# Convolution taps over the carried tokens: one GpSimd sum per head and one small VectorE add per projection, in place of three small VectorE taps

### What does this kernel compute?

```python
mixed = hidden_states @ W_qkv
z = (hidden_states @ W_z).reshape(Bb, Ll, HV, DV)
b = hidden_states @ W_b
a = hidden_states @ W_a
x = jnp.transpose(mixed, (0, 2, 1))
x = jnp.pad(x, ((0, 0), (0, 0), (KCONV - 1, 0)))
y = jax.lax.conv_general_dilated(x, conv_w[:, None, :], (1,), 'VALID', feature_group_count=CONV_DIM, dimension_numbers=('NCH', 'OIH', 'NCH'))
mixed = _silu(jnp.transpose(y, (0, 2, 1)))
q, k, v = jnp.split(mixed, [KEY_DIM, 2 * KEY_DIM], axis=-1)
...
def step(S, inp):
    qt, kt, vt, gt, bt = inp
    S = S * jnp.exp(gt)[..., None, None]
    kv_mem = jnp.einsum('bhk,bhkv->bhv', kt, S)
    delta = (vt - kv_mem) * bt[..., None]
    S = S + kt[..., None] * delta[:, :, None, :]
    o = jnp.einsum('bhk,bhkv->bhv', qt, S)
    return (S, o)
_, oT = jax.lax.scan(step, S0, (qT, kT, vT, gT, bT))
```

### What was edited?

The products of the carried tokens with their weights no longer run on VectorE. Once per head, behind the second spread of decays of the PRE half in its list, GpSimd makes three small products over all four projections (3, 2 and 1 tokens of each) and adds them into `carry` with two additions that wait for each other. In the OWN half VectorE adds the 3 columns of `carry` to the first 3 of the block with one `tensor_tensor`, ahead of the three taps over the bank. ScalarE waits for the sum of the head before, where it waited for the convolution, before it writes `tail` again.

```diff
@@ -104,7 +104,7 @@
     "gpsimd": parts("""
         L_key0/1:1 F_key0/1:1 B_kk/0:1 B_round/0:1 O_gate/0:1 S_0/1:1 O_sum/0:1 F_key1/1:1 A_r0/1:1 A_r1/1:1 W_0/1:1
         L_key1/1:1 W_1/1:1 B_x4/0:1 S_1/1:1 L_key0/0:0 D_1/1:1 W_2/1:1 B_kk/1:1 B_round/1:1 O_gate/1:1 W_3/1:1
-        F_key0/0:0 A_r0/0:0 O_sum/1:1 S_0/0:0 L_key1/0:0 W_z/1:1 F_key1/0:0 S_1/0:0 B_x4/1:1 D_1/0:0
+        F_key0/0:0 A_r0/0:0 O_sum/1:1 S_0/0:0 A_carry/0:0 L_key1/0:0 W_z/1:1 F_key1/0:0 S_1/0:0 B_x4/1:1 D_1/0:0
     """),
 }
 ROUNDS = HK + 2 + max(lag for order in ORDER.values() for _, _, lag in order)
@@ -483,6 +483,8 @@
 
 
         tail = sb("tail", [P, PROJ, TAIL], F32)
+        tail_tap = sb("tail_tap", [P, TAIL - 1, PROJ, TAIL], F32)
+        carry = sb("carry", [P, PROJ, TAIL], F32)
         conv = sb("conv", [P, 2, COLS], F32)
         silu = sb("silu", [P, 2, COLS], F32)
         squares = sb("squares", [P, CH, P], BF16)
@@ -532,7 +534,7 @@
 
         proj_done = [sem(f"proj_done{j}") for j in range(PROJ)]
         conv_started = [sem(f"conv_started{j}") for j in range(PROJ)]
-        tap_done = sem("tap_done")
+        tap_done, tail_tapped, carry_ready = sem("tap_done"), sem("tail_tapped"), sem("carry_ready")
         conv_done = [sem(f"conv_done{j}") for j in range(PROJ)]
         tanh_done = [sem(f"tanh_done{j}") for j in range(PROJ)]
         silu_done = [sem(f"silu_done{j}") for j in range(PROJ)]
@@ -921,7 +923,7 @@
                         last = copy(conv[:, j % 2], bank[:], ACT.Copy, scale=conv_w[:, g // KINDS, tap:tap + 1])
                     if g % KINDS == PRE:
 
-                        wait(act, conv_done[j], counted(j, g - 1))
+                        wait(act, carry_ready, 2 * (g // KINDS))
                         last = copy(tail[:, j, :], newest, ACT.Copy)
                     last.then_inc(conv_started[j], 1)
                 return emit
@@ -1103,22 +1105,22 @@
                         return
                     out, bank = conv[:, j % 2], a_bank(f"A_p{j}", g)
                     wait(dve, conv_started[j], g + 1)
-                    pieces = 2 if g % KINDS == OWN else 1
+                    first = out[:, 0:TAIL]
+                    if g % KINDS == OWN:
+                        wait(dve, carry_ready, 2 * (g // KINDS + 1))
+                        nc.vector.tensor_tensor(first, first, carry[:, j, :], ALU.add).then_inc(tap_done, 1)
+                        taps += 1
                     for k in reversed(range(TAIL)):
                         back = TAIL - k
                         weight = conv_w[:, g // KINDS, j * TAPS + k:j * TAPS + k + 1]
-                        for piece in range(pieces):
-                            if back > 1:
-
-                                wait(dve, tap_done, taps - pieces + 1)
-                            rows = out[:, back:] if piece == 0 else out[:, 0:back]
-                            ahead = bank[:, 0:COLS - back] if piece == 0 else tail[:, j, TAIL - back:]
-                            tap = nc.vector.scalar_tensor_tensor(rows, ahead, weight, rows, ALU.mult, ALU.add)
-                            if back < TAIL or piece < pieces - 1:
-                                tap.then_inc(tap_done, 1)
-                                taps += 1
-                            else:
-                                tap.then_inc(conv_done[j], 1)
+                        wait(dve, tap_done, taps)
+                        rows = out[:, back:]
+                        tap = nc.vector.scalar_tensor_tensor(rows, bank[:, 0:COLS - back], weight, rows, ALU.mult, ALU.add)
+                        if back < TAIL:
+                            tap.then_inc(tap_done, 1)
+                            taps += 1
+                        else:
+                            tap.then_inc(conv_done[j], 1)
                 return emit
 
             def gate(j):
@@ -1299,6 +1301,25 @@
                                             ALU.pow).then_inc(rnorm_done[j], 1)
                 return emit
 
+            def carry_taps(g):
+
+                head = g // KINDS
+                weights = conv_w[:, head].rearrange("p (j k) -> p j k", k=TAPS)
+                for j in range(PROJ):
+                    wait(pool, conv_started[j], g + 1)
+                    wait(pool, conv_done[j], counted(j, g - 1))
+                outs = [carry, tail_tap[:, 0], tail_tap[:, 1]]
+                for k in range(TAIL):
+                    n = TAIL - k
+                    nc.gpsimd.tensor_tensor(outs[k][:, :, 0:n], tail[:, :, k:], weights[:, :, k:k + 1].to_broadcast([P, PROJ, n]),
+                                            ALU.mult).then_inc(tail_tapped, 1)
+                wait(pool, tail_tapped, TAIL * (head + 1))
+                for k in range(1, TAIL):
+                    n = TAIL - k
+                    wait(pool, carry_ready, 2 * head + k - 1)
+                    nc.gpsimd.tensor_tensor(carry[:, :, 0:n], carry[:, :, 0:n], outs[k][:, :, 0:n],
+                                            ALU.add).then_inc(carry_ready, 1)
+
             def spread_decays(p):
 
                 def emit(g):
@@ -1367,7 +1388,8 @@
                                         ALU.mult).then_inc(o_scaled, 1)
 
             mine = {"D_1": mask_decays, "B_kk": set_diagonal, "B_round": pair_inverse, f"B_x{LEVELS - 2}": store_even_half,
-                    "O_gate": gate_output, "O_sum": inverse_rms, "W_z": next_weights(ZP)}
+                    "O_gate": gate_output, "O_sum": inverse_rms, "W_z": next_weights(ZP),
+                    "A_carry": carry_taps}
             for j in range(PROJ):
                 mine[f"W_{j}"] = next_weights(j)
             for p in range(2):
```

### What did one profiled run look like?

The page is one execution under the profiler, slowest core; times in us unless marked ns, Lnnn a source line. Parts: engine busy times, 40 slices in busy tenths (PEclk is TensorE's granted clock), DMA queues, the critical chain, the costliest instruction groups (busy, mean ns, idle before and its releaser), DMA issues. The chain is left out here.

```text
span 1228.5 us, 29491 instructions; the slowest of 8 cores (1222.6 to 1228.5 us)
## 1 busy us (share of the span) xinstructions
PE 1106.5 (90%) x10292; PEld 957.4 (78%) x10292; DVE 928.9 (76%) x1967; ACT 882.2 (72%) x2370; POOL 736.1 (60%) x810
## 2 busy tenths in 40 slices
PE   3667799999999999999999999999999987399997
PEld 3456678888888888888888888888888776278886
DVE  3556688888889888989898898888888754434444
ACT  3367778888888888888888888888888753244431
POOL 3244556767675767666666666676766533367762
PEclk9978899999999999999999999999999998679998
DMA  3100000000000000000000000000000020313300
GB/s 67 44 9 10 10 11 15 15 23 23 18 20 19 19 19 19 18 23 20 23 19 19 19 19 18 19 19 23 15 10 19 2 70 1 103 52 104 103 1 18
DMA packets 38560, 33.07 MB, mean 27 GB/s; under 512 B 5264, under 2 KB 34192, under 8 KB 38416
## 3 DMA queue, kind: packets, MB, share of 16 engines
q1 hardware_dynamic: 37440, 31.08, 8.7%
q10 hardware_dynamic: 976, 0.10, 0.1%
HBM read 30.65 MB, written 0.52 MB: 25 GB/s over the span
## 5 line engine op out<-in xcount | busy, mean ns | idle before, releaser
L1116 DVE SCALAR_TENSOR_TENSOR at_conv<-bank,conv_w,at_conv 128x511 f32<-128x511 f32 x336 | 249.8, 743 | 26.9 <-ACT at_conv L921 16.6
L689 PE MATMUL bank<-x_s,w_s 128*128 128x512 f32 (+1 forms) x768 | 200.5, 395 | 12.0 <-DVE at_conv L1116 10.2
L1310 POOL TENSOR_TENSOR at_spread<-upto,tab_b 128x512 fp32r<-128x512 f32 x128 | 137.0, 1091 | 90.1 <-PE bank L739 90.1
L689 PEld LDWEIGHTS bank<-x_s,w_s 128*128 128x128 f32 x768 | 135.5, 195 | 36.7 <-DVE at_conv L1116 9.2
L1013 ACT ACTIVATE at_inv<-bank 128x512 f16<-128x512 f32 x160 | 96.5, 603 | 34.6 <-PE bank L798 32.5
L1176 DVE TENSOR_TENSOR at_x_l<-bank,level_mask 128x512 f16<-128x512 f32 x128 | 88.2, 689 | 36.0 <-PE bank L779 35.8
L820 PE MATMUL bank<-at_resid_r,at_inv_t 128*128 128x128 f32 x512 | 104.1, 289 | 4.1 <-DVE at_resid_r L1205 2.2
L1351 POOL TENSOR_TENSOR at_k_dec<-at_k_tok,at_last_decay 128x256 f32<-128x256 f32 x128 | 78.8, 620 | 42.0 <-PE bank L820 42.0
L921 ACT ACTIVATE at_conv<-bank,conv_w 128x512 f32<-128x512 f32 x112 | 77.0, 687 | 34.3 <-PE bank L689 33.9
L792 PE MATMUL bank<-at_inv_h,at_x_l 128*128 128x64 f16 x1536 | 79.8, 196 | 19.0 <-ACT at_x_l L1033 11.9
L1018 ACT ACTIVATE at_inv_h<-bank 128x512 f16<-128x512 f32 x160 | 96.6, 603 | 0.0
(11 more groups left out here) (187 smaller groups left out, 3024.2 us busy)
## 6 DMA issues: line engine op xcount, KB each, us to landing
w_raw<-in_w_proj SPq DMA_DIRECT2D x60, 128.0 KB, 2.5
moe_w_raw<-in_w SPq DMA_DIRECT2D x14, 512.0 KB, 5.1
at_w_o<-in_w_out SPq DMA_DIRECT2D x16, 256.0 KB, 2.7
w_raw<-in_w_proj SPq DMA_DIRECT2D x15, 256.0 KB, 3.1
moe_wo_raw<-in_wo SPq DMA_DIRECT2D x7, 512.0 KB, 6.8
w_raw_first<-in_w SPq DMA_DIRECT2D x2, 512.0 KB, 8.1
w_raw<-in_w_proj SPq DMA_DIRECT2D x1, 768.0 KB, 6.5
pre_x_pre<-in_x SPq DMA_DIRECT2D x1, 512.0 KB, 6.3
```

Of the source, the lines that this page charges most:

```text
L689: last = mm(a_bank(name, g)[:, 0:cols.stop - cols.start], w_s[:, a, kt, w_cols(j)], x_s[:, b, kt, cols], start=(n == 0), stop=(n == KT * 3 ...
L1116: tap = nc.vector.scalar_tensor_tensor(rows, ahead, weight, rows, ALU.mult, ALU.add)
L1310: last = nc.gpsimd.tensor_tensor(spread[:, i], consts["upto"][:].unsqueeze(1).to_broadcast([P, HALF, P]), g_part.unsqueeze(2).to_broadcast ...
```

### How fast was the old version?

| | before |
|---|---|
| median of 3 runs | 1229.1 us |
| profiled execution, span of the slowest core | 1228.5 us |
| PE busy | 1106.5 us (90%) |
| DVE busy | 928.9 us (76%), 1967 instructions |
| ACT busy | 882.2 us (72%) |
| POOL busy | 736.1 us (60%), 810 instructions |
| PE busy from 500 to 700 us, all heads under way | 194.62 us of 200 |
| DVE busy in the same stretch | 178.85 us of 200 |
| POOL busy in the same stretch | 135.62 us of 200 |
| granted TensorE clock there | 1.00 |
| PE busy from 60 to 220 us, the first heads | 130.75 us of 160 |

### Faster or slower?

Run time stayed within half a per cent, up by 0.39%.

The changed kernel takes 1234.09 us, the median of 7 runs (1233.21 to 1235.68); before it took 1229.29 us in 7 runs (1228.51 to 1231.39). The ratio is 1.0039 (95% interval 1.0028 to 1.005): slower by 4.8 us, though VectorE has less work than before and TensorE and ScalarE have the same. The profiled execution has a span of 1234.0 us.

The account below looks back on a forecast made before the run. The prediction took TensorE to bound the kernel: 1229.1 us, less 1.9 of convolution waits, less 1.5 in the first heads, plus 1 for a delayed key product, gave 1226.7 us, range 1221.5 to 1231.5.

Parts of the forecast that it names:

- every convolution gets shorter: VectorE's convolutions in the four projections: removing small taps and adding three-column additions relieves some 0.8 us per projection.
- TensorE bounds the kernel, and its 1.9 us of waits for the convolution in 600 us are all that can come back: Steady state, 300 to 900 us: TensorE waits for the convolution only 1.9 us, the most that can come back.
- VectorE is relieved of 47 to 55 us, 0.8 us per projection: VectorE: 77.0 us of small taps removed, 22 to 30 us of additions added; some 3.2 us per head relieved.
- The additions cost 346 to 473 ns each: VectorE's 64 three-column additions, put between the smallest tap's 346 ns and the same-size tap's 473 ns: 22 to 30 us.
- A late key product of GpSimd is the strongest way to the other side, 1232 us: Five GpSimd operations take 2 us or more, delaying the key product 0.3 us in each of 16 heads; slower, chance 0.17.
- 1 to 2 us gained in the first heads: From 60 to 220 us TensorE idles 29 us, partly behind the first own half's convolution; 1 to 2 us gained.

### Why was the prediction wrong?

The prediction gave 1226.7 us, in a range of 1221.5 to 1231.5, with a chance of 0.17 for slower. Measured: 1234.09 us against 1229.29 us.

**The step that failed** is that every convolution gets shorter. The prediction took 0.8 us off each of the four projections and had no term for an addition that is held by GpSimd and holds the taps behind it. The query's convolution, the one that TensorE then waits for, got longer: 3.20 us before, 3.69 us after.

**The main cause** is one instruction per head. The new addition reads two operands from SBUF. In the query projection of the own half it comes 1.36 us after GpSimd's "pair operation" has begun (2.68 us long), is held until that ends, and takes 1.33 us in place of 0.16 us. The pair operation is GpSimd's product of 1024 columns with a mask, `at_inv_h<-at_b_t,pair_mask`. As the addition was put ahead of the three big taps, those over the PSUM bank, they are held as well, so the query's convolution takes 3.69 us and not 3.20, and TensorE waits 0.24 us with the z projection behind it, where it had not waited before. With the query's addition alone moved behind its taps and the rest of the change kept, the kernel took 1227.03 us against 1230.12 us before (0.9976), so the whole loss goes with this one instruction. With no sum at all, but the one-column tap of the old kernel's query put ahead of its first big one, it took 1244.88 us (1.0115).

The Trainium skill's page "SBUF — State Buffer", section "Who interferes with whom", says that a VectorE instruction with two SBUF inputs contends with a GpSimd instruction that reads SBUF, that the one that comes second waits for the whole of the other, and that one with a single SBUF input, outside the modes that use both ports, does not. The trace agrees: the addition ends at 539.09 us and the pair operation at 539.08, while a big tap with one operand in PSUM kept 0.75 us under such an operation.

**TensorE bounds the kernel, and its 1.9 us of waits for the convolution in 600 us are all that can come back.** The number was read rightly, the conclusion was too strong. These waits stood behind the key's convolution, 0.19 us per head, and none behind the query's. The change took them away and put others in their place: 0.24 us per head behind the query's convolution and about 0.10 us in front of the transposes of GpSimd's pair operation. Nor were they a bound. Over 13 heads of the steady state on core 3, from one start of GpSimd's pair operation to another, the kernel with only the query's addition behind its taps is 3.61 us shorter than before, where the listed kind of wait comes to 2.5 us; with one small tap put first it is 14.23 us longer. Why the gain is more than the waits is not shown: TensorE's recorded busy time in the same stretch is smaller too, 738.61 us against 740.62 us, and the ends of its matmuls are modelled, so some waits may hide in it.

**VectorE is relieved of 47 to 55 us, 0.8 us per projection.** The durations did fall by 48.9 us (77.0 us of small taps gone, 28.1 us of additions added), but they are not what VectorE gains: the small taps ran in part at the same time as the big ones, and the busy time fell by 19.8 us (928.9 - 909.1). The convolutions of the own half, measured from first start to last end, were 3.35 (key), 3.20 (query), 2.45 and 3.02 us (values), together 12.02 us per head, and became 2.51, 3.69, 2.51 and 2.51 us, together 11.22: 0.8 us per head and not 3.2. In value 0, where no GpSimd operation holds them (0.21 us each), the three small taps had cost nothing: the big taps depend on each other and start 0.79 us apart with a small tap between them and also without one (2.32 us for three after the change). This is value 0 in the timeline of VectorE before:

```profile
493.02 0.75 DVE L1116 SCALAR_TENSOR_TENSOR at_conv<-bank,conv_w,at_conv 128x511 f32<-128x511 f32 x1 [0.40 <-ACT at_conv L921]
493.69 0.21 DVE L1116 SCALAR_TENSOR_TENSOR at_conv<-at_tail,conv_w,at_conv 128x1 f32<-128x1 f32 x1
493.81 0.74 DVE L1116 SCALAR_TENSOR_TENSOR at_conv<-bank,conv_w,at_conv 128x510 f32<-128x510 f32 x1
```

What the small taps cost was the hold. Their means before the change, 346 to 473 ns against 0.21 us in value 0, already told of it: 0.66 and 0.42 us in the query, 1.11 us in the key.

**The additions cost 346 to 473 ns each.** Their mean, 439 ns, lies in this range, and that hid the error: it is 0.16 us in three projections (0.29 us in the key of two heads) and 1.33 us in the fourth. The mean of a group was used where the place of each instruction decides.

**A late key product of GpSimd is the strongest way to the other side, 1232 us.** The side was right, the way was not. The five GpSimd operations of the sum took about 0.2 us each, 1.05 us from the first of them to the start of the key product, and the key product moved towards its reader on TensorE until 0.49 us of slack was left; TensorE did not wait for it. With the sum made by GpSimd and not used by VectorE the kernel took 1229.91 us against 1230.12 us: the five operations cost nothing that can be measured.

**1 to 2 us gained in the first heads.** Not seen: at 215 us of the span core 3 is 0.1 us ahead of before, and other cores are ahead or behind by more than that in either execution, with their stretches of half clock.

**What is left open.** The key's convolution gained 0.84 us per head, and TensorE got only its 0.19 us of waiting back from it, of which the transposes took 0.10 us again; no run shows what the key's gain alone is worth. The steady state explains about 2.5 us of the 4.8 (2.06 us over 13 heads, for 16). The rest arises in the first heads and behind the last, where the granted clock changes at other places in each execution. It too is gone when the query's addition stands behind its taps, but how it arises is not shown. One profile of the change showed a stretch of 3.4 us at half clock near 187 us on five cores, with the clock at 1.00 on all of them before the change; a second profile of the same kernel showed it on two.

### What carries over to other kernels?

A small VectorE instruction with both operands in SBUF can cost as much as the GpSimd operation that runs beside it: look for the same instruction with two durations, see which GpSimd operation ends with the long one, and put it where the hold falls on nothing, here behind the big taps in one projection and ahead of them in another. Small instructions between dependent big ones may be free already; count what their removal saves by the distance of the big ones, not by their busy time. Before a GpSimd operation is split to shorten such holds, see whether its end is on the path.

### What did the runs show of the hardware beyond what was expected?

- The hold works in both directions. GpSimd's spread of decays, 1.04 us alone, took 1.45 to 1.49 us once in each of 15 heads of the kernel before, beside a SiLU product of VectorE with both operands in SBUF which had begun ahead of it (0.12 us ahead in the steady state). The changed kernel shows 1.45 us in most heads and 1.59 us in the one where both began at the same time.
- An operation of three columns was held for up to 1.17 us (1.33 - 0.16) by an operation of 1024 columns; with the latter as four operations of 256, for 0.23 us (0.39 - 0.16). Its end followed the end of the GpSimd operation by 0.01 to 0.03 us.
- Splitting one GpSimd product of 1024 columns into four of 256 cost 0.43 us (3.11 - 2.68) and, with the change's additions left where they were, made the kernel slower (1240.63 us against 1229.87 us before).
- A swap of two VectorE instructions, one of them of a single column, moved an 8-core kernel of 1230 us by 14.8 us.
